# Moving the second layer's row normalisation ahead of two conversions in ScalarE's queue

## The chip, the cores and the metric

The kernel runs on one core of a Trainium2 chip. Its engines are TensorE (PE in the profile, with weight loads as PEld), VectorE (DVE), ScalarE (ACT), GpSimd (POOL) and SyncE (SP, which issues the DMAs). Each works through its own instructions in the order in which the program wrote them, and waits on semaphores that other engines raise. The metric is the device time of one execution in microseconds (us), lower is better.

## The reference

128 graphs of 128 nodes with 512 features pass through two attention layers, each behind a layer norm and a ReLU, each added to its input. The first layer gates its attention with a cosine test. Cut to what matters:

```python
h = maximum(layernorm(x), 0)                      # layer 0
m = h @ map_w.T + map_b                           # 8 heads of 64
n = m / norm(m per head);  cos_adj = (n @ n.T > 0.1)
q, k = m @ q_w.T + q_b, m @ k_w.T + k_b
p = softmax(q @ k.T / 8)
a = cos_adj * p
x = x + relu((a @ (h @ gcn_map_w.T + b)) @ gcn_W.T / (a.sum(-1) + 1))
h1 = maximum(layernorm(x), 0)                     # layer 1
p1 = softmax(where(adj, (h1@Wq) @ (h1@Wk).T / 8, -big))   # 4 heads of 64
x = x + (p1 @ (h1 @ Wv)) @ Wo + bo
```

## The kernel before, in words

All float32 operands of the large matrix products are held as two float16 halves, an upper one (the value rounded) and a lower one (the rest), and each product is three passes. So every activation that goes into TensorE needs two conversions. ScalarE writes the upper half (`..._upper`), and VectorE or GpSimd the lower half (`..._lower`), which subtracts the upper half from the value.

After a preparation of the weights, the program runs slots, one for each graph. Every engine has a function `slot(s)` that lists its part of the slot by hand, and this list alone sets the order on that engine. Slots are software-pipelined: a slot works on graph t for the first layer's scores, on t+1 and t+2 for projections, and on t-1 to t-5 for the second layer. Projections are done for two graphs at once, so slots come in pairs: an even slot projects m and v (and the second layer's values), an odd slot q and k (and the second layer's lq and lk).

What the change and the steps of the prediction touch, in an odd slot t:

- TensorE: q, the weighted sums, the norms, `k01`, `lq`, the spread of the inverse norms, `k23`, the output `wo`, and last `lk` (L1295). Then the next, even slot begins with the layer-0 scores (`scores`, L1313, tile s_ps), which wait for the lower halves of all k features (`k_lo`) and q features, then with the cosines (c_ps), then with the layer-1 scores (`l1_scores`, L1313, tile mix_ps), which wait until VectorE has written the lower half of lk.
- VectorE: `directions` (L1039), `k_features(s, 1)` (L943), `k_lower(s, 1)` (L966), `result` (L1084), `lqk_lower` for lk (L991), and then the even slot's `scores_mask` (L902) and maximum (L907).
- GpSimd: the lower half of the gated attention (L588), the two lower halves of the directions (L650), and then `norm_l1`: four small instructions (L659, L660, L662, L664) that turn mean and variance into the scale and shift of the second layer's norm, and raise `ln1_step`. After them come `o1_lower` (L577) and, in the even slot, `h1_lower` (L571).
- ScalarE: `h1_rows` (L786) applies scale, shift and ReLU to the 512 features of graph t-1, and it waits for `ln1_step`. `h1_upper` (L794) writes their upper half and waits for `h1_rows`. `qk_upper` (L821) writes the upper half of q or k features after VectorE has evacuated them, and `lqk_upper` (L846) that of lq or lk, straight from PSUM.

The projections share two banks of `proj_ps` in turn. A projection starts once the evacuation of the one before the last is done.

Of the kernel before, what the change touches and what calls it, by code (L numbers as in the profile page):

```python
# [128 lines left out]
def wait(engine, sem, count):  # L129

    if isinstance(count, int) and count <= 0:
        return
    engine.wait_ge(sem, count)
# [21 lines left out]
def build(nc, x, adj, map_w, map_b, q_w, q_b, k_w, k_b, gcn_map_w, gcn_map_b, gcn_W, Wq, Wk, Wv, Wo, bo, out):  # L155
# [13 lines left out]
    with ExitStack() as ctx:  # L169
# [555 lines left out]
        def _(act):  # L725
# [10 lines left out]
            def scores_exp(s):  # L736
                if s.has(0):
                    wait(act, den_done, s.at(lambda t: t - 1))
                    act.wait_ge(mx_done, s.at(lambda t: t + 1))
                    nc.scalar.activation(neg_mx[:, :], mx[:, :], ACT.Copy, bias=LOG_EXP_SCALE, scale=-SCALE).then_inc(neg_mx_done, 1)  # L740
                    act.wait_ge(neg_mx_done, s.at(lambda t: t + 1))
                    exp_rows(e_sb[:, :, :], neg_mx[:, :], H, e_done, row_sum[:, s.n % 2, :])

            def l1_exp(s, behind):
                if s.has(-behind):
                    b = (s.n - behind) % 2
                    act.wait_ge(lmx_done, s.at(lambda t: t - behind + 1))
                    nc.scalar.activation(neg_lmx[:, b, :], lmx[:, b, :], ACT.Copy, bias=LOG_EXP_SCALE, scale=-SCALE).then_inc(neg_lmx_done, 1)
                    act.wait_ge(neg_lmx_done, s.at(lambda t: t - behind + 1))
                    exp_rows(p1_sb[:, b], neg_lmx[:, b, :], H1, p1_done)  # L750
                    act.wait_ge(p1_done, s.at(lambda t: t - behind + 1))
                    wait(act, p1_in[b], s.at(lambda t: 16 * ((t - behind) // 2)))
                    nc.scalar.activation(p1_hl[:, b, 0], p1_sb[:, b], ACT.Copy).then_inc(p1_hi, 1)  # L753

            def e_upper(s):
                if s.has(0):
                    act.wait_ge(ec_done, s.at(lambda t: t + 1))
                    wait(act, et_in, s.at(lambda t: 32 * t))
                    nc.scalar.activation(e_hl[:, 0], e_sb[:, :, :], ACT.Copy).then_inc(e_hi, 1)  # L759

            def v_upper(s, name, ahead):
                if s.has(ahead):
                    u = s.proj(name)
                    act.wait_ge(proj_out[u.bank], u.before + 1)
                    wait(act, av_full, s.at(lambda t: t + ahead - 3))
                    nc.scalar.activation(v_sb[:, 0, (s.n + ahead) % 4, :, 0:DK],
                                         v_rows_sb[:, s.n % 2 + ahead - 2, :].rearrange("p (h d) -> p h d", h=H),
                                         ACT.Copy).then_inc(v_hi, 1)
# [12 lines left out]
            def h1_rows(s):  # L781
                if s.has(-1):
                    a = (s.n - 1) % 2
                    act.wait_ge(ln1_step, s.at(lambda t: 4 * t))
                    wait(act, h1_lo, s.at(lambda t: t - 2))
                    nc.scalar.activation(h1_sb[:, a, :], x1[:, (s.n - 1) % 8, :], ACT.Relu, bias=shift1[:, 0:1],  # L786
                                         scale=rstd1[:, 0:1]).then_inc(h1_done, 1)

            def h1_upper(s):
                if s.has(-1):  # L790
                    a = (s.n - 1) % 2
                    act.wait_ge(h1_done, s.at(lambda t: t))
                    wait(act, h1_in, s.at(lambda t: 16 * (t - 2)))
                    nc.scalar.activation(h1_hl[:, a, 0, :], h1_sb[:, a, :], ACT.Copy).then_inc(h1_hi, 1)  # L794

            def x_rows(s):
                if s.has(3):
                    act.wait_ge(ln0_step, s.at(lambda t: 4 * ((t + 3) // 2 + 1)))
                    for a in range(2):
                        act.wait_ge(x_in[a], s.at(lambda t: 16 * ((t + 3) // 2 + 1)))  # L800
                        nc.scalar.activation(xa[:, a, :], xa[:, a, :], ACT.Relu, bias=shift0[:, a:a + 1],
                                             scale=rstd0[:, a:a + 1]).then_inc(h_done, 1)
                    wait(act, h_in, s.at(lambda t: 16 * (t + 3)))
                    for a in range(2):
                        act.wait_ge(h_done, s.at(lambda t: t + 3 + a + 1))
                        nc.scalar.activation(h_hl[:, a, 0, :], xa[:, a, :], ACT.Copy).then_inc(h_hi, 1)

            def o1_upper(s, behind):
                if s.has(-behind):
                    u = s.mix("o1", back=behind - 4)  # L810
                    act.wait_ge(mix_out[u.bank], u.before + 1)
                    wait(act, o1_in, s.at(lambda t: 16 * (t - behind)))
                    nc.scalar.activation(o_hl[:, 0, :], o1_sb[:, :], ACT.Copy).then_inc(o1_hi, 1)

            def qk_upper(s, name, src, dst, half, done):
                if s.has(1):
                    u = s.proj(f"{name}{2 * half}{2 * half + 1}")
                    act.wait_ge(proj_out[u.bank], u.before + 1)
                    wait(act, s_full, s.at(lambda t: t + 1))
                    c = slice(2 * half, 2 * half + 2)  # L820
                    nc.scalar.activation(dst[:, 0, c, :], src[:, c, :], ACT.Copy).then_inc(done, 1)  # L821

            def squares(s):
                if s.has(2):
                    u = s.proj("m23")
                    act.wait_ge(proj_out[u.bank], u.before + 1)
                    if s.has(0):
                        act.wait_ge(mix_full, s.mix("norm", back=1).full)
                    nc.scalar.activation(sq_t[:, :, :], m_sb[:, :, :], ACT.Square).then_inc(squared, 1)

            def directions_upper(s, g):
                if s.has(1):
                    u = s.mix(f"bc{g}")
                    act.wait_ge(mix_out[u.bank], u.before + 1)
                    if g == 0:
                        wait(act, c_full, s.at(lambda t: t + 1))
                    cols = slice(g * P, (g + 1) * P)
                    nc.scalar.activation(dir_hl[:, 0, :, cols], m_sb[:, :, cols], ACT.Copy).then_inc(dir_hi, 1)

            def lqk_upper(s, name, dst, k):  # L840
                if s.has(-3):
                    u = s.proj(name)
                    act.wait_ge(proj_full, u.full)
                    if s.has(-5):
                        act.wait_ge(mix_full, s.mix("s1b", back=1).full)
                    nc.scalar.activation(dst[:, 0].rearrange("p c n -> p (c n)"), proj_ps[:, u.bank, :], ACT.Copy,  # L846
                                         scale=unscale[:, k:k + 1]).then_inc(lqk_hi, 1)

            def slot(s):
                if s.odd:  # L850
                    x_rows(s)
                    scores_exp(s)
                    o1_upper(s, 5)
                    qk_upper(s, "q", q_sb, q_hl, 0, q_hi)
                    qk_upper(s, "q", q_sb, q_hl, 1, q_hi)
                    e_upper(s)
                    o1_upper(s, 4)
                    qk_upper(s, "k", k_sb, k_hl, 0, k_hi)
                    lqk_upper(s, "lq", lq_hl, LQ)
                    directions_upper(s, 0)  # L860
                    directions_upper(s, 1)
                    qk_upper(s, "k", k_sb, k_hl, 1, k_hi)
                    lqk_upper(s, "lk", lk_hl, LK)
                    h1_rows(s)
                    h1_upper(s)
                else:
                    scores_exp(s)
                    l1_exp(s, 4)
                    e_upper(s)
                    l1_exp(s, 3)  # L870
                    squares(s)
                    v_upper(s, "va", 2)
                    lv_upper(s)
                    h1_rows(s)
                    h1_upper(s)
                    v_upper(s, "vb", 3)
# [14 lines left out]
            act.wait_ge(prep_copied, len(PREP))  # L891
            act.wait_ge(ones_in, ONES)
            over_slots(act, B, slot)

        @block.vector
# [578 lines left out]
```

## Time and profile before

| what | value |
|---|---|
| time, median of 3 runs | 2729.42 us (2725.64 to 2734.35) |
| the profiled execution's own time | 2729.42 us |
| its span | 2727.6 us, 78990 instructions |
| PE busy | 2616.1 us (96%) |
| PEld busy | 2078.9 us (76%) |
| DVE busy | 2067.9 us (76%) |
| POOL busy | 2022.7 us (74%) |
| ACT busy | 1699.0 us (62%) |
| DMA share | 55.2% of 16 engines |

The span is the stretch from the first to the last instruction in the trace, and the execution's time is 1.8 us longer. PE's busy time is the union of its matmuls as the profiler models them. PE has next to no idle time in the middle 38 of the page's 40 slices; the other engines are idle between a quarter and a third of the time and mostly wait for each other. The chain that ended last runs over PE for 80% of the span.

### The profile page before, as it was taken

Reading aid. Unit: us, or ns where it says so; the run is one execution under the profiler, and the core shown is the slowest. Engines: PE = TensorE matmul, PEld = TensorE weight load, DVE = VectorE, ACT = ScalarE, POOL = GpSimd, SP = SyncE. Lnnn points to the kernel's source line nnn. Section 1 sums busy time; section 2 is a strip of 40 time slices with the busy share of each in tenths; the row PEclk is TensorE's granted clock in tenths of the full one; section 3 lists DMA queues with packets and bytes.
Section 4 is the critical chain, followed back from the end, with each engine's and each line's share of the span. In section 5 each row is a group of like instructions: output and inputs, shape, how many; then the busy total and the mean of one; then the engine's idle time right before and its main releaser. Section 6 shows DMA issues by size and latency. Waiting matters only on the chain.

```text
span 2727.6 us, 78990 instructions
## 1 busy us (share of the span) xinstructions
PE 2616.1 (96%) x30809; PEld 2078.9 (76%) x30809; DVE 2067.9 (76%) x3457; ACT 1699.0 (62%) x4501; POOL 2022.7 (74%) x2332
## 2 busy tenths in 40 slices
PE   5789999999999999999999999999999999999985
PEld 3577787787778778778777877787787788778763
DVE  4268777877787877778788777777878877787873
ACT  1257666666666666666676666667666666766753
POOL 0477787778778777877877877787787778778762
PEclk7899999999999999999999999999999999999997
DMA  3145556556555655655665655566555555655643
GB/s 105 36 83 115 100 118 122 106 113 120 113 110 118 123 106 114 116 114 111 117 121 110 113 118 112 107 120 122 108 115 120 107 112 120 118 107 116 117 93 70
DMA packets 829123, 299.08 MB, mean 110 GB/s; under 512 B 772560, under 2 KB 778192, under 8 KB 828752
## 3 DMA queue, kind: packets, MB, share of 16 engines
q1 hardware_dynamic: 828752, 294.04, 55.2%
q8 instruction: 245, 4.01, 0.6%
q14 instruction: 126, 1.03, 0.1%
HBM read 75.80 MB, written 33.55 MB: 40 GB/s over the span
## 4 chain that ended last, share of the span: by engine, by line
PE 80%; DVE 6%; POOL 4%; ACT 3%; DMA 2%; issue 2%; SPq 1%; DVEq 0%; ACTq 0%; POOLq 0%
PE proj_ps L1295 44%; PE proj_ps L1303 22%; PE s_ps L1354 3%; PE mix_ps L1313 2%; PE mix_ps L1373 2%; DVE lk_hl L991 2%; PE s_ps L1313 2%; ACT lk_hl L846 2%; PE mix_ps L1389 1%; PE c_ps L1313 1%; DMA o_t<-o_hl 1%; POOL inv_norm L637 1%; PE mix_ps L1364 1%; PE proj_ps L1397 1%; DVE qk_hl L966 1%
## 5 line engine op out<-in xcount | busy, mean ns | idle before, releaser
L732 ACT ACTIVATE e_ec<-e_ec,neg_mx 128x128 f32<-128x128 f32 x1024 | 396.0, 388 | 4.3
L1295 PE MATMUL proj_ps<-h_t,w_m_hi 128*128 128x256 f16 x2048 | 342.1, 274 | 9.5 <-DMA h_t<-h_hl 9.5
L1295 PE MATMUL proj_ps<-h_t,w_k_hi 128*128 128x256 f16 x2048 | 344.4, 273 | 0.0
L1295 PE MATMUL proj_ps<-h_t,w_q_hi 128*128 128x256 f16 x2048 | 339.5, 273 | 0.0
L1303 PE MATMUL proj_ps<-w_v_hi,h_t 128*128 128x512 f16 x1024 | 325.6, 380 | 0.1
L583 POOL TENSOR_TENSOR p_hl<-p_sb,p_hl 128x512 f16<-128x512 f32 x128 | 148.5, 1160 | 227.0 <-ACT p_hl L753 227.0
L588 POOL TENSOR_TENSOR e_ec<-e_ec 128x1024 f16<-128x1024 f32 x128 | 289.6, 2262 | 15.7 <-ACT e_ec L759 15.7
L1295 PE MATMUL proj_ps<-h_t,w_m_lo 128*128 128x256 f16 x1024 | 280.3, 274 | 0.0
L1295 PE MATMUL proj_ps<-h_t,w_k_lo 128*128 128x256 f16 x1024 | 280.1, 274 | 0.0
L1295 PE MATMUL proj_ps<-h_t,w_q_lo 128*128 128x256 f16 x1024 | 279.1, 273 | 0.0
L966 DVE TENSOR_TENSOR qk_hl<-qk_sb,qk_hl 128x512 f16<-128x512 f32 x128 | 177.2, 1384 | 118.9 <-ACT qk_hl L821 118.7
L1295 PEld LDWEIGHTS proj_ps<-h_t,w_m_hi 128*128 128x128 f16 x2048 | 195.9, 98 | 39.0 <-issue 9.8
L571 POOL TENSOR_TENSOR h_hl<-h_sb,h_hl 128x512 f16<-128x512 f32 x128 | 148.4, 1159 | 98.2 <-ACT h_hl L794 98.2
L1295 PEld LDWEIGHTS proj_ps<-h_t,w_q_hi 128*128 128x128 f16 x2048 | 195.3, 98 | 28.5
L1295 PEld LDWEIGHTS proj_ps<-h_t,w_k_hi 128*128 128x128 f16 x2048 | 196.3, 98 | 21.9
L637 POOL TENSOR_TENSOR inv_norm<-sq_sum,minus_half 128x16 f32<-128x16 f32 x64 | 186.5, 2913 | 25.9 <-DVE sq_sum L1025 25.9
L943 DVE SCALAR_TENSOR_TENSOR qk_sb<-proj_ps,unscale,bias_q 128x512 f32<-128x512 f32 x128 | 96.1, 751 | 143.0 <-PE proj_ps L1295 143.0
L1303 PEld LDWEIGHTS proj_ps<-w_v_hi,h_t 128*128 128x128 f16 x1024 | 100.1, 98 | 135.5 <-DVE m_sb L943 28.6
L913 DVE SCALAR_TENSOR_TENSOR e_ec<-c_ps,e_ec 128x1024 f32<-128x1024 f32 x128 | 156.2, 1220 | 62.1 <-ACT e_ec L732 62.1
L1303 PE MATMUL proj_ps<-w_v_lo,h_t 128*128 128x512 f16 x512 | 194.0, 379 | 0.0
L732 ACT ACTIVATION_READ_ACCUMULATOR e_ec<-e_ec,neg_mx 128x1 f32 x1024 | 191.3, 187 | 0.0
L821 ACT ACTIVATE qk_hl<-qk_sb 128x512 f16<-128x512 f32 x256 | 157.8, 623 | 38.7 <-DVE qk_sb L943 33.1
(205 smaller groups left out, 7661.9 us busy)
## 6 DMA issues: line engine op xcount, KB each, us to landing
xa<-in_x_dram SPq DMA_DIRECT2D x128, 256.0 KB, 3.6
xres<-in_x_dram SPq DMA_DIRECT2D x128, 256.0 KB, 2.8
out_dram<-ybuf SPq DMA_DIRECT2D x128, 256.0 KB, 2.5
h_t<-h_hl SPq DMA_TRANSPOSE x256, 3.2
ec_t<-e_ec SPq DMA_TRANSPOSE x256, 3.2
adj_in<-in_adj_dram SPq DMA_DIRECT2D x128, 16.0 KB, 2.1
p_t<-p_hl SPq DMA_TRANSPOSE x128, 3.3
o_t<-o_hl SPq DMA_TRANSPOSE x128, 3.3
```

The lines of the kernel that those rows point to most:

```text
L571: nc.gpsimd.tensor_tensor(h1_hl[:, a, 1, :], h1_sb[:, a, :], h1_hl[:, a, 0, :], ALU.subtract).then_inc(h1_lo, 1)
L583: nc.gpsimd.tensor_tensor(p1_hl[:, b, 1], p1_sb[:, b], p1_hl[:, b, 0], ALU.subtract).then_inc(p1_lo, 1)
L588: nc.gpsimd.tensor_tensor(e_hl[:, 1], e_sb[:, :, :], e_hl[:, 0], ALU.subtract).then_inc(e_lo, 1)
L637: nc.gpsimd.tensor_tensor(inv_norm[:, :], sq_sum[:, :], minus_half[:, :], ALU.pow).then_inc(inv_norm_done, 1)
L732: ins = nc.scalar.activation(e[:, h, :], e[:, h, :], ACT.Exp, bias=neg[:, h:h + 1], scale=SCALE, accum_out=sums[:, h:h + 1])
L821: nc.scalar.activation(dst[:, 0, c, :], src[:, c, :], ACT.Copy).then_inc(done, 1)
L913: nc.vector.scalar_tensor_tensor(out=e_sb[:, :, :], in0=c_ps[:, :, :].rearrange("p a (b n) -> p (a b) n", b=4), scalar=THRESHOLD * DIR_SCA ...
L943: nc.vector.scalar_tensor_tensor(out=dst[:, c0:c0 + 2, :], in0=proj_ps[:, u.bank, :].rearrange("p (c n) -> p c n", c=2), scalar=factor, in ...
L966: nc.vector.tensor_tensor(k_hl[:, 1, c, :], k_sb[:, c, :], k_hl[:, 0, c, :], ALU.subtract).then_inc(k_lo, 1)
L1295: ins = nc.tensor.matmul(out, w[a][:, i, c * P:(c + 1) * P], h[:, :, b, i, :], start=n == 0, stop=n == len(passes) - 1)
L1303: ins = nc.tensor.matmul(ps, h[:, a, i, :], w[b][:, i, :], start=first and n == 0, stop=n == len(passes) - 1)
L1313: ins = nc.tensor.matmul(outs[half][c], st[r, a, c, cols], mv[r, b, c, cols], start=n == 0, stop=n == 2)
```

## The change

In the odd slot of ScalarE, `h1_rows` and `h1_upper` moved ahead. Before, they stood at the end, behind the upper halves of k (second half) and lk. Now `h1_rows` stands in front of the k conversion, and `h1_upper` between it and the lk conversion. The even slot is as it was, and nothing changes in the instructions themselves.

```diff
@@ ScalarE, slot(s), odd
                     lqk_upper(s, "lq", lq_hl, LQ)
                     directions_upper(s, 0)
                     directions_upper(s, 1)
+                    h1_rows(s)
                     qk_upper(s, "k", k_sb, k_hl, 1, k_hi)
+                    h1_upper(s)
                     lqk_upper(s, "lk", lk_hl, LK)
-                    h1_rows(s)
-                    h1_upper(s)
                 else:
```

On ScalarE, one odd slot in the steady loop, from the lq conversion to the next slot's first instruction. Before:

```order
L846 ACTIVATE lq_hl<-proj_ps,unscale 128x512 [waits mix_full,proj_full]
L838 ACTIVATE dir_hl<-m_sb 128x4x128 [waits c_full,mix_out0]
L838 ACTIVATE dir_hl<-m_sb 128x4x128 [waits mix_out1]
L821 ACTIVATE qk_hl<-qk_sb 128x512 [waits s_full,proj_out1]
L846 ACTIVATE lk_hl<-proj_ps,unscale 128x512 [waits mix_full,proj_full]
L786 ACTIVATE h1_sb<-x1,shift1,rstd1 128x512 [waits h1_lo,ln1_step]
L794 ACTIVATE h1_hl<-h1_sb 128x512 [waits h1_in,h1_done]
L740 ACTIVATE neg_mx<-mx 128x8 [waits mx_done,den_done]
```

The same place after the change:

```order
L846 ACTIVATE lq_hl<-proj_ps,unscale 128x512 [waits mix_full,proj_full]
L838 ACTIVATE dir_hl<-m_sb 128x4x128 [waits c_full,mix_out0]
L838 ACTIVATE dir_hl<-m_sb 128x4x128 [waits mix_out1]
L786 ACTIVATE h1_sb<-x1,shift1,rstd1 128x512 [waits h1_lo,ln1_step]
L821 ACTIVATE qk_hl<-qk_sb 128x512 [waits s_full,proj_out1]
L794 ACTIVATE h1_hl<-h1_sb 128x512 [waits h1_in,h1_done]
L846 ACTIVATE lk_hl<-proj_ps,unscale 128x512 [waits mix_full,proj_full]
L740 ACTIVATE neg_mx<-mx 128x8 [waits mx_done,den_done]
```

The k conversion (L821) and the lk conversion (L846) now stand behind the instruction that waits for `ln1_step`. The order on TensorE, VectorE, GpSimd and SyncE is the same in both kernels.

## Rows read from the trace of the kernel before

**Rows 1.** The page, part 1: busy time by engine.

```profile
PE   2616.1 (96%) x30809; PEld 2078.9 (76%) x30809; DVE 2067.9 (76%) x3457; ACT 1699.0 (62%) x4501; POOL 2022.7 (74%) x2332
```

**Rows 2.** Waits: who waited for whom, us in total, times, longest.

```profile
PE proj_ps L1397 <- DVE lq_hl L991: 9.6, 9, 1.1
...
PE s_ps L1313 <- DVE qk_hl L966: 4.6, 2, 2.3
```

**Rows 3.** Timeline of ACT: start, duration, engine, line, tiles, [idle before].

```profile
1397.82 1.23 ACT L838 ACTIVATE dir_hl<-m_sb 128x512 f16<-128x512 f32 x2 [2.22 <-DVE m_sb L1039]
1399.19 0.63 ACT L821 ACTIVATE qk_hl<-qk_sb 128x512 f16<-128x512 f32 x1
1402.54 0.69 ACT L846 ACTIVATE lk_hl<-proj_ps,unscale 128x512 f16<-128x512 f32 x1 [2.72 <-PE proj_ps L1295]
1403.12 0.80 ACT L786 ACTIVATE h_sb<-x,shift,rstd 128x512 f32<-128x512 f32 x1
1403.96 0.63 ACT L794 ACTIVATE h_hl<-h_sb 128x512 f16<-128x512 f32 x1
```

**Rows 4.** Timeline of POOL, the same odd slot's end.

```profile
1399.65 1.15 POOL L650 TENSOR_TENSOR dir_hl<-m_sb,dir_hl 128x512 f16<-128x512 f32 x1
...
1400.88 0.51 POOL L659 TENSOR_SCALAR ve<-mv 128x1 f32<-128x1 f32 x1
...
1402.44 0.19 POOL L664 TENSOR_TENSOR shift<-nm,rstd 128x1 f32<-128x1 f32 x1
...
1404.66 1.15 POOL L571 TENSOR_TENSOR h_hl<-h_sb,h_hl 128x512 f16<-128x512 f32 x1 [1.41 <-ACT h_hl L794]
```

**Rows 5.** Timeline of DVE, the same place.

```profile
1399.85 1.49 DVE L966 TENSOR_TENSOR qk_hl<-qk_sb,qk_hl 128x512 f16<-128x512 f32 x1 [0.69 <-ACT qk_hl L821]
1401.27 0.74 DVE L1084 SCALAR_TENSOR_TENSOR ybuf<-proj_ps,y_scale,x 128x512 f32<-128x512 f32 x1
1403.26 0.75 DVE L991 SCALAR_TENSOR_TENSOR lk_hl<-proj_ps,unscale,lk_hl 128x512 f16<-128x512 f32 x1 [1.25 <-ACT lk_hl L846]
1403.92 1.21 DVE L902 SCALAR_TENSOR_TENSOR e_ec<-adj_in,s_ps 128x1024 f32<-128x1024 uint8 x1
```

**Rows 6.** Timeline of PE, the same place.

```profile
1402.43 0.84 PE L1313 MATMUL s_ps<-qk_hl 64*128 64x128 f16 x24
1403.11 0.83 PE L1313 MATMUL c_ps<-dir_hl 64*128 64x128 f16 x24
1404.07 0.84 PE L1313 MATMUL mix_ps<-lk_hl,lq_hl 64*128 64x128 f16 x24
```

**Rows 7.** Timeline of POOL, the same four instructions in the even slot.

```profile
1416.52 0.19 POOL L659 TENSOR_SCALAR ve<-mv 128x1 f32<-128x1 f32 x1
...
1417.76 0.19 POOL L664 TENSOR_TENSOR shift<-nm,rstd 128x1 f32<-128x1 f32 x1
```

**Rows 8.** Timeline, the first pair's end: DVE, then ACT, then PE.

```profile
168.76 0.69 DVE L966 TENSOR_TENSOR qk_hl<-qk_sb,qk_hl 128x512 f16<-128x512 f32 x1 [0.70 <-ACT qk_hl L821]
...
169.57 0.81 ACT L786 ACTIVATE h_sb<-x,shift,rstd 128x512 f32<-128x512 f32 x1 [0.84 <-POOL shift L664]
...
169.51 0.84 PE L1313 MATMUL s_ps<-qk_hl 64*128 64x128 f16 x24 [2.23 <-DVE qk_hl L966]
```

**Rows 9.** Timeline of PE and POOL in two uncommon pairs.

```profile
1323.09 0.84 PE L1313 MATMUL s_ps<-qk_hl 64*128 64x128 f16 x24
...
1323.63 0.19 POOL L664 TENSOR_TENSOR shift<-nm,rstd 128x1 f32<-128x1 f32 x1
...
1801.34 0.19 POOL L664 TENSOR_TENSOR shift<-nm,rstd 128x1 f32<-128x1 f32 x1
...
1801.65 0.56 PE L1313 MATMUL s_ps<-qk_hl 64*128 64x128 f16 x14
```

**Rows 10.** Windows: busy time by engine (xinstructions), PEclk, DMA share, GB/s.

```profile
196.00:200.00 4.00, 2.34 (x20) 2.06 (x21) 3.05 (x6) 1.91 (x4) 3.87 (x5) 1.00 0.62 163
...
2667.00:2670.40 3.40, 3.40 (x16) 1.89 (x15) 1.60 (x3) 0.06 (x1) 1.84 (x6) 0.52 0.70 149
```

## The prediction

> **What bounds the kernel now.** I read the page's busy shares first: PE is busy 2616.1 us of the 2727.6 us span [rows 1], the others idle a quarter or more. So whatever makes PE wait adds to the time, and delays elsewhere count only once they reach PE. Then the waits: PE's are few. The scores have waited for k's lower half only twice, 4.6 us in all, and the output matmul for lq's evacuation nine times, 9.6 us [rows 2]. What I needed is how close the moved work stands to those waits, so I read one odd slot's end on each engine in the timeline, and went through all pairs for the same points.
>
> Take the slot whose successor's scores start at 1402.43 (S below) [rows 6]. ScalarE finishes the directions at 1399.05, converts k (L821) at 1399.19 to 1399.82, and then idles 2.72 us until PE has finished lk. Only after the lk conversion, at 1403.12, does it run `h1_rows` [rows 3]. VectorE writes k's lower half (L966) until 1401.34, so the scores find it 1.09 us early [rows 5, 6]. GpSimd finishes the directions' lower halves at 1400.80. The four small steps of `norm_l1` run from 1400.88, and the last, whose signal `h1_rows` waits for, ends at 1402.63, that is S + 0.20 [rows 4]. The idle place in ScalarE's queue is real, but the data for `h1_rows` isn't there yet: it comes 0.2 us after PE has begun the next slot.
>
> **The change, step by step.** Nothing is added or removed; three conversions trade places. The even slot is untouched. The cost is what queues behind the waiting `h1_rows`: the conversion of k and, behind it, that of lk. VectorE waits for both in order, with `result` (L1084), the lower half of lk (L991) and the next slot's mask (L902) queued behind; PE waits for the lower halves of k and of lk.
>
> 1. *When the shift is ready.* L659 takes 0.51 us here [rows 4], but 0.19 in the even slot [rows 7]. The end of the 0.51 (1401.39) falls on the end of VectorE's L966 (1401.34) [rows 5], and L966 itself takes 1.49 us here, begun while L650 still ran (until 1400.80) [rows 4], against 0.69 at 168.76 [rows 8]. I read this as the two engines shutting each other out. After the change L966 is still waiting when `norm_l1` runs, so I take the even slot's time for the four steps, 1.43 us (1416.52 to 1417.95) [rows 7]: 1400.88 + 1.43 = 1402.31. If the shut-out doesn't go, it stays at 1402.63.
> The Trainium skill (SBUF — State Buffer, section on the two separate sides of SBUF) says that VectorE and GpSimd share one pair of ports under an exclusive lock, and whoever starts first keeps it for the whole instruction, a VectorE instruction with two SBUF inputs among them. The trace agrees in both directions with the 0.51 and the 1.49; by the rule the sum below comes to 2841 us, and with both durations kept as the usual rows have them it would be the dearer rival, 2911 us.
> 2. *ScalarE.* `h1_rows` starts 0.03 later, 1402.34, and takes 0.80 [rows 3]: 1403.14. Independent conversions start 0.11 before the last one's end (1402.54 + 0.69 against 1403.12) [rows 3]: k from 1403.03 to 1403.66, `h1_upper` to 1404.20, lk (0.69) from 1404.09 to 1404.78.
> 3. *VectorE.* L966 starts 0.03 after its input (1399.82, 1399.85) [rows 3, 5], at 1403.69. GpSimd has only the short `o1_lower` left and then waits for `h1_upper` (it idles 1.41 us before L571 already now) [rows 4], so nothing shuts it out: 0.69 us, not 1.49, until 1404.38. Bounds for this term are 0.69 and 1.49. `result` then ends at 1405.05, the lower half of lk runs 1404.97 to 1405.72 (durations and the overlap of 0.07 as in [rows 5]).
> 4. *PE.* It starts 0.06 after L991's end (1404.01, 1404.07) [rows 5, 6]. Scores: 1404.44 instead of 1402.43, so PE idles about 2.0 us. Scores and cosines take 0.68 each (1402.43, 1403.11) [rows 6], which lets the layer-1 scores start at 1405.80; lk's lower half allows 1405.78. Before, they started at 1404.07, 0.3 of it a wait for the same operand. So PE gives back 0.3 of its 2.0, and goes on 1.72 us late.
> 5. *Does it catch up?* VectorE's mask started just before L991's end (1403.92) [rows 5] and does so again, at 1405.64: also 1.72 late. From both, the even slot (exp, gate, m, values) and then the odd slot hang as before, PE's matmuls full. GpSimd's four steps hang on the odd slot's own chain of norms and directions. So the next pair pays anew.
>
> Over the pairs: 63 even slots (graphs 2 to 126) follow an odd one that has k and `h1_rows`. In 44 the shift comes near S + 0.20. In nine, those of the 1.07 us wait for lq (9.6 / 9) [rows 2], it comes at S + 0.73 (1323.82 against 1323.09) [rows 9], the cost then 1.72 + 0.52 = 2.24; the second pair, still in the ramp, I put with them. In eight it comes at S - 0.12 (1801.53 against 1801.65) [rows 9]: 1.40. In the first pair `h1_rows` starts at 169.57 [rows 8]; with 0.81, 0.63 and 0.69 less one overlap, and two handovers, the scores start at about 171.7 instead of 169.51: 2.2. Sum: 44 x 1.72 + 10 x 2.24 + 8 x 1.40 + 2.2 = 75.7 + 22.4 + 11.2 + 2.2 = 111.5 us. The tail (graph 127 on) has no k to delay, and there the shift is ready before lk is: nothing. The profiled execution took 2729.42 us, 1.8 above its span, and is the median of the runs, so 2729.4 + 111.5 = 2841 us.
>
> A bound below comes from the spread of pairs: if all pairs become like the eight (1.40 x 63 = 88), 2818; and if the nine late pairs lose their extra 1.55 us (1.07 of it PE's wait in the odd slot, 0.5 the later shift) to a new rhythm, 14 less, 2804. No gain is to be had from `h1_upper` itself: it ends at 1404.20 instead of 1404.59 [rows 3], and the transposition of h1 that follows is needed a slot later.
>
> **Rivals.**
> *The shut-out stays.* For it: L966 has a median of 1.49. Against: GpSimd is idle at the new place. Then the shift is 0.32 later and L966 0.80 longer, 1.12 more for each pair: 111.5 + 63 x 1.12 = 182, so 2911 us. With only the 0.32, 2862.
> *The clock falls.* Each pair now has one idle stretch of 2.0 us on PE. Where PE had waited several microseconds in the tail, its granted clock then was 0.52 of 2.4 GHz, near the 1.2 GHz level, from 2667.0 to 2670.4, busy throughout [rows 10]; as much half-speed work in each pair would cost 1.7 us more: 2841 + 107 = 2948 us. Against it: from 196 to 200 PE was busy 2.34 of 4.00 us, with a single idle stretch of 2.0, and its clock stayed at 1.00 [rows 10].
> *Not slower: the shift is early enough.* If `norm_l1` ended by about 1400.3, `h1_rows` and k's conversion would fit into the 2.72 us of idle time [rows 3], and L966 would end before S - 0.06. That is 2.0 us earlier than step 1 has it, and before GpSimd has even finished L650 (1400.80), in whose queue `norm_l1` stands behind. Only a GpSimd chain that runs 2 us ahead of PE, with the longer pair giving it room, would do it; then 2729 us. But that chain starts from PE's norm matmuls, so it moves with PE.
> *A new rhythm absorbs part*: the lower bounds above, 2804 to 2818.
>
> **Chances.** Forecast, 2825 to 2858: 0.76. Shut-out wholly or partly kept, 2862 to 2911: 0.09. Clock: 0.03. New rhythm below 2825: 0.09. Not slower: 0.03. The range of 8 in 10 takes in the rhythm's bound and the first part of the shut-out: 2806 to 2875. A measurement of this kernel can tell about 0.3% (8 us) from no change. All cases but one lie far above that: faster 0.01, same 0.02, slower 0.97.
>
> **What would show it.** In the changed kernel's profile, `h1_rows` should show about 63 waits on GpSimd's last step of `norm_l1` (L664), each 3 us or more; PE's wait for L966 before the scores should be about 2.0 us, 63 times, some 125 us in all, with 0.3 a pair returned at the layer-1 scores. L966 of the second half should take 0.69, L659 0.19. The pair should last 41.4 us. If scores wait less than 1 us, step 1 or 2 is wrong; if L966 keeps 1.49, step 3; if PE's granted clock in the loop is under 1.00, step 4; if the waits are there but the time is not, step 5.

## The result and the profile after

The changed kernel takes 2866.8 us (median, 2865.4 to 2871.1) against 2729.5 us before: a ratio of 1.0505, 95% interval 1.0484 to 1.0525. The forecast was 2841 us, with a range of 2806 to 2875. So the direction and the range held, and the loss of 137 us is 26 us more than the 111.5 us forecast.

The page's shares and the waits of the changed kernel. A row of the waits says who waited for whom, the sum in us, how many times, the longest:

```profile
PE 2635.6 (92%) x30809; PEld 2103.3 (73%) x30809; DVE 2011.8 (70%) x3457; ACT 1684.7 (59%) x4501; POOL 1993.1 (70%) x2332
...
PE 54%; POOL 24%; issue 8%; DVE 7%; ACT 3%; DMA 2%; SPq 1%; DVEq 0%; ACTq 0%; POOLq 0%
...
ACT h_sb L786 <- POOL shift L664: 231.5, 67, 4.8
...
PE s_ps L1313 <- DVE qk_hl L966: 130.3, 64, 4.2
...
PE proj_ps L1397 <- DVE lq_hl L991: 9.5, 9, 1.1
```

PE fell from 96% busy to 92% [rows 1], and GpSimd now holds 24% of the chain that ended last (4% before). ScalarE waits 67 times for the shift, where it used to idle for PE instead. PE's wait for k's lower half grew from 4.6 us in two cases to 130.3 us in 64 [rows 2]. The nine waits for lq stayed. But PE's busy time also rose, from 2616.1 to 2635.6 us, with the same 30809 matmuls: this is a loss that no wait shows.

One common pair after the change, in the timeline (start, duration, engine and line, tiles, [idle before]). It answers to [rows 3 to 6]:

```profile
1385.82 1.23 ACT L838 ACTIVATE dir_hl<-m_sb 128x512 f16<-128x512 f32 x2 [1.62 <-DVE m_sb L1039]
1390.34 0.81 ACT L786 ACTIVATE h_sb<-x,shift,rstd 128x512 f32<-128x512 f32 x1 [3.29 <-POOL shift L664]
1391.06 0.61 ACT L821 ACTIVATE qk_hl<-qk_sb 128x512 f16<-128x512 f32 x1
1392.10 0.67 ACT L846 ACTIVATE lk_hl<-proj_ps,unscale 128x512 f16<-128x512 f32 x1
...
1388.88 0.19 POOL L659 TENSOR_SCALAR ve<-mv 128x1 f32<-128x1 f32 x1
...
1390.12 0.19 POOL L664 TENSOR_TENSOR shift<-nm,rstd 128x1 f32<-128x1 f32 x1
...
1391.71 0.69 DVE L966 TENSOR_TENSOR qk_hl<-qk_sb,qk_hl 128x512 f16<-128x512 f32 x1 [4.55 <-ACT qk_hl L821]
1392.32 0.75 DVE L1084 SCALAR_TENSOR_TENSOR ybuf<-proj_ps,y_scale,x 128x512 f32<-128x512 f32 x1
1392.98 0.74 DVE L991 SCALAR_TENSOR_TENSOR lk_hl<-proj_ps,unscale,lk_hl 128x512 f16<-128x512 f32 x1
...
1392.46 0.84 PE L1313 MATMUL s_ps<-qk_hl 64*128 64x128 f16 x24 [1.96 <-DVE qk_hl L966]
```

Read it downwards as the relay it is. The shift is ready at 1390.31, `h1_rows` starts 0.03 later, the k conversion behind it ends at 1391.67, L966 at 1392.40, and the scores start 0.06 later, after 1.96 us of idle PE. A pair is an even slot and the odd one behind it, from one even slot's scores to the next one's; 61 of them, from graph 4 to graph 124, are compared from here on. From the shift's end to the scores it is 2.15 us in each of the 61. L659 takes 0.19 us and L966 0.69, as forecast. The common pair takes 41.38 us against 39.67.

The same kernel has pairs that look alike up to the scores and then go apart. PE's timeline, the scores of two neighbouring pairs (378.57 and 419.94) and what follows, then windows over the m features behind the scores, one in the first pair and two in the second (stretch, length, busy us of each engine; the third number from the right is the granted clock):

```profile
378.57 0.84 PE L1313 MATMUL s_ps<-qk_hl 64*128 64x128 f16 x24 [1.96 <-DVE qk_hl L966]
380.68 0.39 PE L1295 MATMUL proj_ps<-h_t,w_m_hi 128*128 128x256 f16 x2
385.93 0.89 PE L1354 MATMUL s_ps<-v_sb,ec_t 128*128 128x65 f16 x24
...
419.94 0.84 PE L1313 MATMUL s_ps<-qk_hl 64*128 64x128 f16 x24 [1.96 <-DVE qk_hl L966]
422.77 0.61 PE L1295 MATMUL proj_ps<-h_t,w_m_hi 128*128 128x256 f16 x2
428.92 0.89 PE L1354 MATMUL s_ps<-v_sb,ec_t 128*128 128x65 f16 x24
```

```profile
380.00:384.00 4.00, 4.00 (x59) 3.55 (x54) 3.88 (x5) 1.66 (x8) 2.32 (x4) 1.00 0.90 165
422.00:426.00 4.00, 4.00 (x38) 3.12 (x35) 2.84 (x4) 2.28 (x12) 1.70 (x3) 0.67 0.67 134
...
422.00:424.00 2.00, 2.00 (x22) 1.46 (x19) 1.97 (x3) 0.28 (x2) 1.40 (x2) 0.50 0.63 138
```

PE is busy all the time in all three windows, but at a granted clock of 1.00 in the first and of 0.67 on average over the second, and the third shows its first half at 0.50, the 1.2 GHz level. There the first two m matmuls take 0.61 us instead of 0.39. From the scores to the weighted sums (L1354) it is 7.36 us in the first pair and 8.98 us in the second. Of the 61 pairs, 44 take 7.4 us and 17 take 8.8 to 9.0, together 26.7 us more. In each of the 17 the granted clock is under 1.00 somewhere between the scores and the weighted sums, and in none of the 44. Without these 26.7 us the loss of 137 us would be 110.6, where 111.5 was forecast. In the kernel before, all 61 take 7.5 to 7.7 us.

### The profile page after: what moved, and what is told of

The parts are those of the page before. It is cut to its first block, busy times and chain, and to the rows that moved or that the text cites. A ratio compares the mean times of both kernels' runs of the same rounds, so it can differ in the third digit from the quotient of the medians.

```text
span 2864.2 us, 78990 instructions
## 1 busy us (share of the span) xinstructions
PE 2635.6 (92%) x30809; PEld 2103.3 (73%) x30809; DVE 2011.8 (70%) x3457; ACT 1684.7 (59%) x4501; POOL 1993.1 (70%) x2332
## 4 chain that ended last, share of the span: by engine, by line
PE 54%; POOL 24%; issue 8%; DVE 7%; ACT 3%; DMA 2%; SPq 1%; DVEq 0%; ACTq 0%; POOLq 0%
PE proj_ps L1295 23%; PE proj_ps L1303 18%; POOL inv_norm L637 6%; POOL e_ec L588 4%; POOL dir_hl L650 4%; PE s_ps L1313 4%; PE c_ps L1313 3%; POOL qk_hl L609 2%; POOL inv_rows L643 2%; DVE qk_hl L966 2%; PE mix_ps L1313 2%; ACT qk_hl L821 2%; DMA o_t<-o_hl 2%; PE s_ps L1354 1%; POOL rstd L662 1%
## 5 line engine op out<-in xcount | busy, mean ns | idle before, releaser
L966 DVE TENSOR_TENSOR qk_hl<-qk_sb,qk_hl 128x512 f16<-128x512 f32 x128 | 125.2, 978 | 355.0 <-ACT qk_hl L821 354.6
L1295 PE MATMUL proj_ps<-h_t,w_m_hi 128*128 128x256 f16 x2048 | 350.7, 278 | 9.4 <-DMA h_t<-h_hl 9.4
L588 POOL TENSOR_TENSOR e_ec<-e_ec 128x1024 f16<-128x1024 f32 x128 | 287.2, 2244 | 17.1 <-ACT e_ec L759 17.1
L786 ACT ACTIVATE h_sb<-x,shift,rstd 128x512 f32<-128x512 f32 x128 | 103.4, 808 | 231.5 <-POOL shift L664 231.5
L1313 PE MATMUL s_ps<-qk_hl 64*128 64x128 f16 x3072 | 112.6, 222 | 130.3 <-DVE qk_hl L966 130.3
L1313 PEld LDWEIGHTS s_ps<-qk_hl 64*128 64x128 f16 x3072 | 89.7, 97 | 152.2 <-DVE qk_hl L966 148.1
```

What stands on the lines that cost most here:

```text
L588: nc.gpsimd.tensor_tensor(e_hl[:, 1], e_sb[:, :, :], e_hl[:, 0], ALU.subtract).then_inc(e_lo, 1)
L966: nc.vector.tensor_tensor(k_hl[:, 1, c, :], k_sb[:, c, :], k_hl[:, 0, c, :], ALU.subtract).then_inc(k_lo, 1)
L1295: ins = nc.tensor.matmul(out, w[a][:, i, c * P:(c + 1) * P], h[:, :, b, i, :], start=n == 0, stop=n == len(passes) - 1)
L1313: ins = nc.tensor.matmul(outs[half][c], st[r, a, c, cols], mv[r, b, c, cols], start=n == 0, stop=n == 2)
```

## The experiments

Each was timed beside the kernel before on the same chip. That kernel took 2730.0 us beside the second, the sixth and the seventh experiment, and 2727.5 us beside the others; the ratios below go by these.

**Only the shift earlier.** On GpSimd, in the odd slot, on top of the change:

```diff
+                    norm_l1(s)
                     e_lower(s)
                     directions_lower(s, 0)
                     directions_lower(s, 1)
-                    norm_l1(s)
```

> The changed ScalarE order, with norm_l1 on GpSimd moved ahead of the three lower halves (L588, L650 twice) in the odd slot, so that the shift is ready before ScalarE reaches h1_rows. Theory 1 (the cost is the wait of h1_rows for the shift, with the k and lk conversions queued behind it): the wait goes, the scores start within 0.6 us of their old place, PE's wait for L966 falls from 130 us to under 45 us, time 2730 to 2770 us. Rival (the place of the 0.8 us conversion in front of k costs by itself, or GpSimd's later lower halves take the place of the wait): 2800 us or more, with a new releaser in front of PE.

Measured: 2717.5 us, ratio 0.9961 (0.9949 to 0.9974). ScalarE's order is that of the change, and the whole loss is gone; the kernel is even 10 us faster than before. The waits of this run:

```profile
ACT h_sb L786 <- POOL shift L664: 7.8, 6, 2.4
```

`h1_rows` in front of k's conversion costs nothing once its input is there. The cause of the loss is the wait for the shift, not the place. My expectation had the time too high: it allowed the scores to come up to 0.6 us late. L966 of the second half does lose time now, 1.26 us in the usual pair against 0.69 in the changed kernel, as it starts while L650 runs. But it is done early enough: PE waits for it in none of the 61 pairs.

**The gain, by itself.** The same GpSimd edit on the kernel before, ScalarE's order untouched. The late pairs of that kernel are those in which PE waits for lq.

> ScalarE's order as in the kernel before; only norm_l1 on GpSimd stands ahead of the lower halves L588 and L650, as in the run before with the changed ScalarE order. Theory 3 (the gain of that run over the kernel before comes from the port: in nine pairs L966 of the first k half waited 2.2 to 2.6 us behind GpSimd's L588 and made PE wait 1.05 us for lq, and with norm_l1's short steps there it finds the port free): no L966 over 1.8 us, PE's nine waits for lq gone, 2714 to 2720 us also with the old ScalarE order. Rival (the gain needs h1_rows early): 2727 us.

Measured: 2715.9 us, ratio 0.995 (0.9935 to 0.9965). So the gain doesn't need the changed ScalarE order; both versions are faster than both kernels, and they can't be told apart. What was gained shows in one of the nine late pairs of the kernel before, on DVE and POOL, the first k half:

```profile
1315.15 2.57 DVE L966 TENSOR_TENSOR qk_hl<-qk_sb,qk_hl 128x512 f16<-128x512 f32 x1 [2.13 <-ACT qk_hl L821]
1317.64 0.74 DVE L991 SCALAR_TENSOR_TENSOR lq_hl<-proj_ps,unscale,lq_hl 128x512 f16<-128x512 f32 x1
...
1315.05 2.12 POOL L588 TENSOR_TENSOR e_ec<-e_ec 128x1024 f16<-128x1024 f32 x1
```

GpSimd's L588 began 0.10 us before L966, which ended 0.55 us after L588 (1317.17), though L966 alone takes 0.69. So it did nearly all of its work after the other instruction had ended; lq's lower half came late, and PE waited 1.05 us. Nine L966 of 2.2 to 2.6 us stand in that trace, in the nine late pairs. A late pair takes 41.23 us instead of 39.67, and nine times the difference is 14 us, the whole gain. With `norm_l1` early there is none:

```profile
1348.88 1.16 POOL L609 TENSOR_TENSOR qk_hl<-qk_sb,qk_hl 128x512 f16<-128x512 f32 x1
1350.12 0.68 POOL L659 TENSOR_SCALAR ve<-mv 128x1 f32<-128x1 f32 x1
...
1350.06 0.69 DVE L966 TENSOR_TENSOR qk_hl<-qk_sb,qk_hl 128x512 f16<-128x512 f32 x1 [2.08 <-ACT qk_hl L821]
...
L966 DVE TENSOR_TENSOR qk_hl<-qk_sb,qk_hl x128: 657/1306/1714, 125.1 to 2624.4; 128x512 f16<-128x512 f32 x128
```

Now it is the short L659 that waits (0.68 instead of 0.19), the longest L966 is 1.71 us (last row: least, median, most in ns), and PE waits for lq no more (in the version above, with the changed ScalarE order, once, for 0.18 us). The Trainium skill (SBUF — State Buffer, section on the two separate sides of SBUF) puts it as an exclusive lock on a shared pair of ports that whoever starts first holds for the whole instruction. The trace agrees in both directions, at 2.57 and at 0.68 us.

**Where h1_upper stands.** `h1_upper` is back at the end, `h1_rows` stays ahead of k:

```diff
                     h1_rows(s)
                     qk_upper(s, "k", k_sb, k_hl, 1, k_hi)
-                    h1_upper(s)
                     lqk_upper(s, "lk", lk_hl, LK)
+                    h1_upper(s)
```

> Only h1_rows stands ahead of the k conversion; h1_upper is back at the end of the slot, behind lk. Theory 1: h1_upper costs nothing where it stands, since VectorE is busy with L966 and result while it runs; the time stays at that of the changed kernel, 2860 to 2872 us. Rival: h1_upper in front of lk costs its 0.5 us of ScalarE in each of 63 pairs; 2833 us or so.

Measured: 2865.1 us, ratio 1.05 (1.0476 to 1.0523). The common pair takes 41.37 us against 41.38. The place of `h1_upper` in front of lk costs nothing, as VectorE isn't free for lk's lower half before then: in the changed kernel lk's conversion ends at 1392.77, and `result` holds VectorE until 1393.07.

**Only lk behind the wait.** Both h1 conversions between k and lk:

```diff
-                    h1_rows(s)
                     qk_upper(s, "k", k_sb, k_hl, 1, k_hi)
+                    h1_rows(s)
                     h1_upper(s)
                     lqk_upper(s, "lk", lk_hl, LK)
```

> h1_rows and h1_upper both stand between the k and the lk conversion. Theory 1: k is on time and the scores start as in the kernel before; h1_rows waits for the shift, lk's lower half comes 1.5 us late, and the idle time moves behind the cosines (about 1.8 us). 63 pairs times 1.5 and the uneven pairs: about +97 us, 2826 us if TensorE's clock stays up, and up to 25 us more if it falls in as many pairs as in the changed kernel. Rival (only the delay of k's conversion matters): 2729 us.

Measured: 2823.1 us, ratio 1.0359 (1.0338 to 1.038). The waits of this run:

```profile
PE mix_ps L1313 <- DVE lk_hl L991: 104.9, 64, 2.6
```

The common pair takes 41.16 us, 1.49 more than before, where 1.5 was expected. The wait only moved, from the scores to the layer-1 scores. The expected 97 us plus at most 25 for the clock came out as 95.5: here the way from the layer-1 scores to the weighted sums was lengthened, by 1.6 us, in only 4 pairs: none of the 54 with an idle stretch of 1.3 to 1.7 us in front of them, three of the six with 2.1, and the one with 2.6.

**PE kept busy in the idle stretch.** On top of the change, in front of the scores' wait for `k_lo` (the wait for `x1_done`, which frees the bank, goes ahead):

```diff
+                    wait(pe, x1_done, s.at(lambda t: t - 1))
+                    if not s.odd and s.n >= 2:
+                        for _ in range(8):
+                            nc.tensor.matmul(s_ps[:, 0].rearrange("p b n -> p (b n)"), w_v[0][:, 0, 0:P],
+                                             w_v[0][:, 1, :], start=True, stop=True)
                     pe.wait_ge(k_lo, s.at(lambda t: 2 * (t // 2 + 1)))
                     pe.wait_ge(q_lo, s.at(lambda t: 2 * (t // 2 + 1)))
-                    wait(pe, x1_done, s.at(lambda t: t - 1))
```

> The changed kernel with eight matmuls of 512 columns (about 1.73 us at full clock) put in front of the wait for k's lower half in every even slot from graph 2 on, so that TensorE works through most of its idle 1.96 us; their result is overwritten by the scores. Theory 2 (the part of the loss above the forecast is TensorE's granted clock, which falls to about half after the idle stretch in 18 or so of the 63 pairs, 1.5 us each): the way from the scores to the weighted sums is 7.4 us in all pairs and the time falls by about 25 us, to 2840 us, although work was added. Rival (those pairs are slow for another reason, such as a DMA or GpSimd): 2867 us or more.

Measured: 2835.3 us, ratio 1.04 (1.038 to 1.042). 504 matmuls more, and about 30 us less than the change. PE's timeline of one pair:

```profile
999.21 1.89 PE L1325 MATMUL s_ps<-w_v_hi 128*128 128x512 f16 x8
1001.34 0.84 PE L1313 MATMUL s_ps<-qk_hl 64*128 64x128 f16 x24 [0.24 <-DVE qk_hl L966]
```

The scores still start at their late time, 41.38 us after those of the pair before, but the idle stretch is down to 0.24 us, and in all 61 pairs it is 7.4 us from the scores to the weighted sums. With no fall of the clock left in them, the waits cost 107.8 us against the kernel before, where the forecast's arithmetic has 111.5. The 30 us less than the change are mostly the clock and not all of it: this trace has six late pairs among the 61 instead of nine, at 2.1 us each. The next run has ten late pairs and a single fall, and costs 109.4 us.

**Half of it.** The same with four matmuls.

> The changed kernel with four matmuls of 512 columns (0.87 us) in front of the wait for k's lower half, so about 1.1 us of the idle stretch is left. Theory 2 (the clock falls after idle stretches of about 2 us and up in some pairs, and not after 1.6 or 1.05): no fall, 2836 us like the run with eight. Rival (any idle stretch at this place risks it in proportion to its length): half of the 25 us stays, 2850 us.

Measured: 2839.3 us, ratio 1.0407 (1.0391 to 1.0422), with 0.8 to 1.1 us left idle in 50 pairs and 1.6 in ten. Not one of these was slow afterwards; the single slow one followed the early stretch of 2.3 us.

**A longer stretch.** On top of the change, in front of `norm_l1` in the odd slot, two instructions of one column each on a spare tile:

```diff
+                    if s.has(-1):
+                        for i in range(2):
+                            nc.gpsimd.tensor_scalar(spare[:, s.n + 3 + i:s.n + 4 + i], minus_half[:, 0:1], -1.0, None, ALU.mult)
                     norm_l1(s)
```

> The changed kernel with two spare one-column GpSimd instructions in front of norm_l1 in every odd slot, about 0.5 us together, so that the shift comes later. Theory 1: the scores follow the shift at a constant 2.15 us, so each of 63 pairs is 0.5 us longer, 33 us. Theory 2: the idle stretch grows to 2.5 us, after which the clock fell in 14 of 17 cases, so it falls in some 50 pairs instead of 17, 1.5 us each: 50 us more. Together 2867 + 33 + 50 = 2950 us. Rival (falls don't depend on the length of the stretch): 2900 us.

Measured: 2897.3 us, ratio 1.0624 (1.0605 to 1.0644). The two put the shift off by 0.33 us rather than 0.5. One pair's scores (the lines from here on stand four further down than in the kernel before):

```profile
1365.25 0.84 PE L1317 MATMUL s_ps<-qk_hl 64*128 64x128 f16 x24 [2.29 <-DVE qk_hl L970]
```

From the shift to the scores it is 2.15 us here too. The common pair takes 41.71 us, 0.33 more. The clock fell in 28 pairs instead of 17, 45.1 us against 26.7. That makes 21 + 18 = 39 us; the measured step is 30, and only five pairs were late ones instead of nine, at about 2.1 us each, which gives back some 8. So my 2950 was too high on both terms, and the rival's 2900 nearer, though its reason is wrong, since the number of falls did rise.

## Why the prediction was right, and where it wasn't

- Step 1, the shift: right. The freed port made L659 0.19 us in every one of the odd slots, and the shift comes 1.43 us after L659's start.
- Steps 2 and 3: right to 0.03 us. L966 took 0.69, so the rival "the shut-out stays" is out.
- Step 4, the scores' delay and what PE gets back: the idle stretch of 2.0 us was 1.96, the pair's 1.72 us was 41.38 - 39.67 = 1.71; the late pairs' 2.24 was 43.46 - 41.23 = 2.23. What failed here is that the sum holds nothing for the clock. I had priced its fall as a rival for all pairs or none, with a chance of 0.03, and took one stretch of 2.0 us early in the trace [rows 10] for proof that it stays at 1.00. It fell in 17 of 61 pairs, at 1.6 us each, and the sign that I had named for step 4 being wrong, a granted clock under 1.00 in the loop, is there. The price of one fall (1.7) was close, its frequency wasn't: one case that went well says little of 63. The range held because it had been made wide for other rivals, the rhythm and a part of the shut-out, and that is luck as far as the clock goes.
- Step 5: right. Nothing downstream caught up. Refilling the idle stretch and the earlier shift show it from both sides: 107.8 and 109.4 us with it filled or half filled, nothing with the shift early.
- The uneven pairs: their count was right, nine with the longer idle stretch of 2.5 us and eight with the shorter one of 1.6. The nine late ones aren't a rhythm, as I had it for the lower bound, but the shut-out between VectorE and GpSimd: they go when `norm_l1` moves, in both ScalarE orders.

That the shift's lateness causes the loss is shown. That the extra 26 us is the granted clock is shown by the granted clock of the 17 slow pairs and by the two runs with a filled stretch. Why it falls in one of two pairs with the same 1.96 us of idle time and not in the other stays open.

## What to carry to other kernels

An idle stretch in an in-order queue is only useful to work whose input is there by then: before moving a conversion into it, read when its last input arrives, and list what is queued behind it. Here the fix was on the producer's side, four short instructions moved ahead on GpSimd. And when a matmul engine gets a new periodic idle stretch, price the clock for a share of the repetitions, from several stretches of that length, not for all or none.

## What the runs showed of the hardware

I had not expected how graded the clock's answer is. Here are the 61 pairs of each of five kernels (the change, "rows only ahead", "k first", "four matmuls filled in" and "shift later") by PE's idle stretch in front of the scores (with k first: of the layer-1 scores), and how often the clock fell after it:

| idle stretch, us | pairs | clock fell |
|---|---|---|
| 0.8 to 1.1 (four matmuls filled in) | 50 | 0 |
| 1.3 to 1.7 (k first; four filled in; the change; rows only ahead) | 78 | 0 |
| 1.9 to 2.1 (the change; rows only ahead; shift later; k first) | 103 | 28 |
| 2.2 to 2.3 (shift later; four filled in) | 48 | 21 |
| 2.5 to 2.6 (the change; rows only ahead; k first) | 18 | 15 |
| 2.8 (shift later) | 5 | 4 |
| 3.1 to 3.5 (the change; rows only ahead; shift later) | 3 | 3 |

The Trainium skill (TensorE: Matmul & The Clock Gate, the part on the HAM clock gate) says that a hardware monitor sets the array's clock, full or half, by how busy the engine has been recently. The trace agrees: behind the idle stretch that ends at 419.94 the granted clock is 0.50 from 422 to 424.

The other point is the port: that GpSimd started 0.1 us before VectorE cost VectorE 1.9 us (2.57 against 0.69), and the order of short instructions on GpSimd was enough to turn it, worth 0.4 to 0.5% of the kernel.
